# Four row scalings of the second layer on ScalarE, and an earlier gather of expert rows

**Profile.** One profiled execution on the slowest core, in us unless ns is written; L12 is line 12 of the kernel. 1 busy time (PEld: TensorE's weight loads), 2 busy tenths in 40 slices (PEclk: granted clock), 3 DMA queues, 4 the chain that ended last, 5 costly groups with the idle time before them and its releaser, 6 DMA issues.

```text
span 1218.9 us, 19175 instructions
## 1 busy us (share of the span) xinstructions
PE 1062.5 (87%) x6753; PEld 676.0 (55%) x6753; DVE 955.7 (78%) x1490; ACT 622.3 (51%) x1111; POOL 305.6 (25%) x371
## 2 busy tenths in 40 slices
PE   6669989999777897789889997998998989999897
PEld 6457877788633443454554454464455446546454
DVE  6857988879468896799699889889979988665524
ACT  2637767665243542546545653645644553463632
POOL 2066545554121410420321042032014130100000
PEclk9669999999988897999899998999998999999999
DMA  7668767777237244326425533444642541230020
GB/s 183 210 191 261 223 208 233 234 232 213 81 92 146 88 122 88 114 80 126 109 90 121 129 105 96 103 115 118 119 123 90 123 107 37 36 71 29 17 48 18
DMA packets 96621, 150.24 MB, mean 123 GB/s; under 512 B 26536, under 2 KB 55536, under 8 KB 96464
## 3 DMA queue, kind: packets, MB, share of 16 engines
q1 hardware_dynamic: 73392, 72.33, 23.7%
q0 software_dynamic: 22976, 76.43, 21.2%
q10 hardware_dynamic: 160, 0.26, 0.1%
HBM read 124.33 MB, written 11.54 MB: 111 GB/s over the span
## 4 chain that ended last, share of the span: by engine, by line
PE 31%; DVE 22%; issue 8%; ACT 5%; DMA 3%; POOL 3%; SPq 0%; DVEq 0%; ACTq 0%; POOLq 0%
PE bank L1246 7%; DVE neg_max L1769 4%; DVE sc_state L298 3%; PE bank L1335 3%; ACT probs L1570 2%; PE bank L1275 2%; PE bank L1326 2%; POOL expert_out L1723 2%; PE bank L1252 2%; PE bank L1294 2%; DMA q_all<-turned_rows 2%; PE bank L1340 1%; DVE sc_y L315 1%; PE bank L1330 1%; DVE sc_ub L308 1%
## 5 line engine op out<-in xcount | busy, mean ns | idle before, releaser
L1570 ACT ACTIVATE probs<-bank 128x1024 f32<-128x1024 f32 (+1 forms) x192 | 169.2, 881 | 239.9 <-PE bank L1252 178.3
L1769 DVE TENSOR_REDUCE neg_max<-bank 128x2 f32<-128x1024 f32 (+3 forms) x256 | 202.8, 813 | 101.6 <-PE bank L1252 65.9
L1246 PE MATMUL bank<-q_all,kk 49*128 49x512 f32 (+3 forms) x1024 | 198.1, 486 | 35.2 <-ACT probs L1570 27.0
L212 POOL DMA_DIRECT2D sc_bc_wide<-scan_bc x128 | 73.1, 573 | 416.5 <-DVE sc_ub L291 220.7
L1246 PEld LDWEIGHTS bank<-q_all,kk 49*128 49x128 f32 x1024 | 85.5, 192 | 135.9 <-ACT probs L1570 63.1
L779 PE MATMUL bank<-xcol,wst 128*128 128x256 f32 x624 | 149.8, 384 | 0.6 <-ACT xcol L841 0.6
L298 DVE TENSOR_TENSOR_SCAN sc_state<-sc_a,sc_ub 128x1024 f32<-128x1024 f32 x64 | 145.9, 2280 | 0.0
L1294 PE MATMUL bank<-kr,q_all 48*128 48x512 f32 (+3 forms) x512 | 111.9, 472 | 27.9 <-DVE neg_max L1769 26.4
L900 POOL DMA_INDIRECT xrow<-sorted_in,token_of x78 | 103.4, 1326 | 118.2 <-PE bank L766 64.0
L779 PEld LDWEIGHTS bank<-xcol,wst 128*128 128x128 f32 x624 | 114.2, 193 | 13.6 <-issue 0.9
L925 DVE SCALAR_TENSOR_TENSOR hid<-bank,wst,gel 128x256 f32<-128x256 f32 x156 | 67.4, 474 | 37.9 <-issue 24.5
(11 more groups left out here) (312 smaller groups left out, 1765.8 us busy)
## 6 DMA issues: line engine op xcount, KB each, us to landing
sc_bc_wide<-scan_bc POOLq DMA_DIRECT2D x128, 512.0 KB, 5.0
wst<-in_wexp SPq DMA_DIRECT2D x39, 512.0 KB, 4.3
rec_wide<-head_recips SPq DMA_DIRECT2D x31, 256.0 KB
p_t<-gates_turned SPq DMA_DIRECT2D x14, 512.0 KB, 6.1
q_all<-p_t SPq DMA_DIRECT2D x48, 128.0 KB, 4.8
q_all<-q_kind SPq DMA_DIRECT2D x46, 128.0 KB, 4.3
sorted_out<-xrow SPq DMA_DIRECT2D x7, 640.0 KB, 6.4
rows_all<-in_x SPq DMA_DIRECT2D x8, 256.0 KB, 5.2
```

The source lines that it names most:

```text
L1246: mm(bank[1][:, par, at:at + n], kk[rows, b % 2, kt * P:(kt + 1) * P], q_all[rows, quad // 2 % 3, pair, kt * P:L].bitcast(F32), start=(at ...
L1570: af(probs[:, slot % RING, :, 0:width], bank[1][:, :, 0:width], ACT.Exp, scale=0.125).then_inc(s["p_ready"], 1)
L1769: last = v.tensor_reduce(neg_max[:, quad % 2, pr:4:2, i], bank[0][:, :, at:at + (i + 1) * P], AX, ALU.max, negate=True)
```

**Starting point.**

| | us |
|---|---|
| median of 3 runs | 1221.0 (1219.41 to 1221.23) |
| profiled execution, its own time | 1220.68 |
| profiled execution, span | 1218.9 |
| TensorE matmul busy | 1062.5 (87%) |
| VectorE busy | 955.7 (78%) |
| ScalarE busy | 622.3 (51%) |
| GpSimd busy | 305.6 (25%) |

**Task.**

```python
x = L0_attn_x                                  # (8, 512, 128)
xn = _layernorm(x, axis=-1)
s = _L0_attn_ref(xn, ...)                      # selective scan, 16 states
g = _silu(_L0_ffn_ref(xn, ...))                # two of eight experts a row, weighed by their gates
x = x + s * g
xn = _layernorm(x, axis=-1)                    # "norm":  (x - mean) * rstd
s = _L1_attn_ref(xn, WQ, WK, WV)               # causal softmax attention, one head
#  _L1_ffn_ref(xn, ...):
#    x = xn + _attention(_rmsnorm(xn, w_ln1), ...)   # "scale": xn times one factor a row; 16 heads
#    h = _rmsnorm(x, w_ln2)                          # "scale2": x times one factor a row
#    return x + _moe(h, ...)                         # one shared and two of eight experts
g = _silu(_L1_ffn_ref(xn, ...))
return x + s * g
```

**Modification.** Four scalings with one factor a row are made by ScalarE, one activation for each 128 x 128 tile with the factor as `scale`: the first half of the expert combination (in a slot of its own, -23, instead of -22 on VectorE), the norm, the scaling of the first RMS norm and that of the second. The norm becomes `x * rstd + shift`, and VectorE makes `shift = -mean * rstd` for the four tiles in one operation. The first sequence keeps the old form of the first three, the last sequence that of the second RMS norm. The gather of expert rows moves from slot -25 to slot -27.

```diff
 WHEN = dict(
-    gather=-25, fetch=-23, combine=-22, silu0=-21, end0=-20, roots=-20, norm=-19, turn_xn=-18, scale=-18, turn_xr=-17,
+    gather=-27, fetch=-23, weigh_first=-23, combine=-22, silu0=-21, end0=-20, roots=-20, norm=-19, turn_xn=-18, scale=-18, turn_xr=-17,
...
# in ScalarE's program
+                    if (b := due(slot, "weigh_first")) is not None and b >= 1:
+                        act.wait_ge(rows_gathered, 16 * 2 * J * b)
+                        for j in range(J):
+                            last = af(expert_out[:, 0, j, :], expert_out[:, 0, j, :], ACT.Copy, scale=t["gate2"][:, 0, b * J + j:b * J + j + 1])
+                        last.then_inc(s["half0_ready"], 1)
...
+                    if (b := due(slot, "norm")) is not None and b >= 1:
+                        act.wait_ge(s["shift_ready"], b)
+                        if b >= ROWS_KEPT:
+                            act.wait_ge(s["x2_ready"], b - ROWS_KEPT + 1)
+                        for j in range(J):
+                            last = af(xn[:, b % ROWS_KEPT, j, :], xt[:, b % 3, j, :], ACT.Identity, scale=rstd[:, j:j + 1], bias=shift[:, j:j + 1])
+                        last.then_inc(s["xn_ready"], 1)
+                    if (b := due(slot, "scale")) is not None and b >= 1:
+                        act.wait_ge(s["xn_ready"], b + 1)
+                        act.wait_ge(s["rrms_ready"], b + 1)
+                        for j in range(J):
+                            last = af(xr[:, j, :], xn[:, b % ROWS_KEPT, j, :], ACT.Copy, scale=rrms[:, j:j + 1])
+                        last.then_inc(s["xr_ready"], 1)
+                    if (b := due(slot, "scale2")) is not None and b < B - 1:
+                        act.wait_ge(s["rrms2_ready"], b + 1)
+                        if b >= 1:
+                            act.wait_ge(s["stored"], 16 * b)
+                        for j in range(J):
+                            last = af(xm_of(b)[:, j, :], x2_of(b)[:, j, :], ACT.Copy, scale=rrms2[:, j:j + 1])
+                        last.then_inc(s["xm_ready"], 1)
...
# in VectorE's program
                     elif (b := due(slot, "combine")) is not None:
                         dve.wait_ge(rows_gathered, 16 * 2 * J * b)
-                        for j in range(J):
-                            last = v.tensor_scalar(expert_out[:, 0, j, :], expert_out[:, 0, j, :], t["gate2"][:, 0, b * J + j:b * J + j + 1],
-                                                   None, ALU.mult)
-                        link(last)
+                        dve.wait_ge(s["half0_ready"], b)
...
                     if (b := due(slot, "norm")) is not None:
                         dve.wait_ge(s["rstd_ready"], b + 1)
-                        if b >= ROWS_KEPT:
-                            dve.wait_ge(s["x2_ready"], b - ROWS_KEPT + 1)
-                        for j in range(J):
-                            last = v.tensor_scalar(xn[:, b % ROWS_KEPT, j, :], xt[:, b % 3, j, :], mv[:, j, 0:1], rstd[:, j:j + 1],
-                                                   ALU.subtract, ALU.mult)
-                        last.then_inc(s["xn_ready"], 1)
-                    if (b := due(slot, "scale")) is not None:
+                        if b >= 1:
+                            v.scalar_tensor_tensor(shift[:], mv[:, :, 0], -1.0, rstd[:], ALU.mult, ALU.mult).then_inc(s["shift_ready"], 1)
+                        else:
...
+                    if (b := due(slot, "scale")) == 0:
                         dve.wait_ge(s["xn_ready"], b + 1)
                         dve.wait_ge(s["rrms_ready"], b + 1)
                         v.tensor_tensor(xr[:], xn[:, b % ROWS_KEPT, :, :], rrms[:].unsqueeze(2).to_broadcast([P, J, P]), ALU.mult).then_inc(s["xr_ready"], 1)
-                    if (b := due(slot, "scale2")) is not None:
+                    if (b := due(slot, "scale2")) == B - 1:
...
-                        if 1 <= b < B - 1:
-                            dve.wait_ge(s["stored"], 16 * b)
                         v.tensor_tensor(xm_of(b), x2_of(b), rrms2[:].unsqueeze(2).to_broadcast([P, J, P]), ALU.mult).then_inc(s["xm_ready"], 1)
```

More of the change, by code:

```diff
@@ L1017, in layer1 @@
         xn_t, xr_t = sb("xn_t", [P, L]), sb("xr_t", [P, L])
-        stats, mv = sb("stats", [P, J, 6]), sb("mv", [P, J, 2])
+        stats, mv, shift = sb("stats", [P, J, 6]), sb("mv", [P, J, 2]), sb("shift", [P, J])
         spread2, rstd, rrms = sb("spread2", [P, J]), sb("rstd", [P, J]), sb("rrms", [P, J])
@@ L1061, in layer1 @@
                  "gates_psum gates_t_ready gates_out gates_in g1_psum silu1_ready u1_psum hm1_ready hm_ready moe_psum moe_ready tanh_ready "
-                 "out_ready stored dve_chain pool_chain moe0_parts tanh0_parts grow_parts pick_ready")
+                 "out_ready stored dve_chain pool_chain moe0_parts tanh0_parts grow_parts pick_ready half0_ready shift_ready")
         s = dict(zip(names.split(), sems_of_stage(" ".join("l1_" + n for n in names.split()), own, taken)))
@@ L1880, in _ @@
                         dve.wait_ge(s["rstd_ready"], b + 1)
-                        if b >= ROWS_KEPT:
-                            dve.wait_ge(s["x2_ready"], b - ROWS_KEPT + 1)
-                        for j in range(J):
-                            last = v.tensor_scalar(xn[:, b % ROWS_KEPT, j, :], xt[:, b % 3, j, :], mv[:, j, 0:1], rstd[:, j:j + 1],
-                                                   ALU.subtract, ALU.mult)
-                        last.then_inc(s["xn_ready"], 1)
-                    if (b := due(slot, "scale")) is not None:
+                        if b >= 1:
+                            v.scalar_tensor_tensor(shift[:], mv[:, :, 0], -1.0, rstd[:], ALU.mult, ALU.mult).then_inc(s["shift_ready"], 1)
+                        else:
+                            for j in range(J):
+                                last = v.tensor_scalar(xn[:, b, j, :], xt[:, b, j, :], mv[:, j, 0:1], rstd[:, j:j + 1],
+                                                       ALU.subtract, ALU.mult)
+                            last.then_inc(s["xn_ready"], 1)
+                    if (b := due(slot, "scale")) == 0:
                         dve.wait_ge(s["xn_ready"], b + 1)
```

**Effect.** The kernel now needs 1.2% less time.

| | before, us | after, us |
|---|---|---|
| median | 1220.2 (4 runs, 1218.5 to 1221.2) | 1204.0 (4 runs, 1200.6 to 1212.8) |
| ratio after to before | | 0.9879 (95%: 0.9844 to 0.9914) |
| profiled execution, own time | 1220.68 | 1200.57 |
| profiled execution, span | 1218.9 | 1198.8 |

The change makes the kernel 1.2% faster: 14.8 us by the ratio, 16.2 us by the medians, and by its interval 10 to 19 us. The profiled execution after is the fastest of its four, so the two traces lie 20 us apart, somewhat more than the medians.

The account below looks back on a forecast made before the run. VectorE's chain was taken to bound the norm and projection slots, with TensorE nearly full: 14.4 us plus 2.5 us for the gather is 16.9, about two thirds kept, 1221 - 11 = 1210 us, 8 in 10 between 1201 and 1219.

Parts of the forecast that it names:

- 7 x (2.25 - 0.2) us on the chain: VectorE's norm and projection slots: 2.25 us a sequence leave the chain, one 128x4 operation of 0.2 us returns; 14.4 us.
- 2.5 us for the gather: Before the weighing: the earlier gather can end VectorE's one wait of 2.5 us.
- the cut of a third: Of 16.9 us about two thirds, 11 us, kept, as TensorE becomes the limit and handing over to ScalarE costs latency.
- Weighing: On VectorE's part of the chain: moving it to ScalarE takes off 0.80 us a sequence.
- Norm: On VectorE's part of the chain: moving it takes off 0.85 us a sequence; VectorE gets one 128x4 operation, 0.2 us.
- Second RMS scaling: On VectorE's part of the chain: moving it to ScalarE takes off 0.60 us a sequence.
- The cost of ScalarE's operations: On ScalarE: 16 added operations of 128x128, near 0.3 us each by the squares, 4.7 us a sequence.
- ScalarE's room: Before the fp32r copy ScalarE waits about 4 us a sequence for VectorE's key; the second scaling can fill that.
- The strongest case for the other side: ScalarE's norm waits for VectorE's shift, exponentials come 3 us later a sequence: about 1227 us; chance of slower 0.13.

**Why the prediction was right, and where its division was off.**

**The main cause of the 15 us is time taken off VectorE in slots where the chain of waits runs over it.** With ScalarE's scalings kept, but VectorE made to do all four once more into a tile nobody reads, the kernel took 1221.8 us, as much as the kernel before (ratio 1.0003, 0.9983 to 1.0022): VectorE's 23.6 us of added work cost 17.7 us, of which an unknown part may be the clock (a median of 0.940 granted, against 0.945). In the other direction the change takes 20.0 us off VectorE (955.7 to 935.7) and the median falls by 16.2.

**The time and the way to it.** The forecast was 1210 us, from 7 x (2.25 - 0.2) us on the chain and 2.5 us for the gather, 16.9 in sum, of which two thirds were kept because TensorE would take over and the hand-over would cost. The measured 1204.0 us lies in the range of 1201 to 1219. The gain's interval, 10 to 19 us, holds the whole sum and the two thirds, so whether the cut of a third was right these times don't say; it was a guess and not worked out.

**The division among the parts.** The forecast gave each moved scaling what it had on the chain: weighing 0.80, norm 0.85, second RMS scaling 0.60 us a sequence, less 0.2 for the shift. Whole-kernel times are too coarse for such parts, but the stretch from the first VectorE operation of the combination to the making of the key (`kk`), each taken by the start of its first operation, repeats itself within hundredths of a microsecond in most sequences. Its pieces, us, medians over the seven sequences of each trace:

```
kernel                                        combination to   statistics   norm     us of the
                                              statistics       to norm      to key   whole kernel
before                                        9.28             3.51         11.28    1220.2
weighing and gather alone                     8.37             3.51         11.26    1210.8
second RMS scaling alone                      9.28             3.51         10.85    1218.1
norm and both RMS scalings, not the weighing  9.28             3.70         10.51    1215.8
changed, norm and first RMS scaling undone    8.37             3.51         10.85    1207.1
changed                                       8.36             3.70         10.51    1204.0
changed, norm and scaling one operation each  8.37             3.70          9.83    1197.2
```

- *Weighing*, 5.6 us by the sum: 0.92 us a sequence in the table, 6.4 in seven. As whole kernels, weighing and gather alone measured 9.6 us (ratio 0.9921, 0.9890 to 0.9952), nearly two thirds of the gain, against 5.6 + 2.5 = 8.1 by the sum. VectorE's own rows around the combination shrink from 1.97 to 1.09 us, since the weighed half is there when it begins and nothing has to wait for the first operation's end.
- *Norm*, 7 x (0.85 - 0.2) = 4.6 us by the sum. This is the term that was too large. The sum counted what VectorE loses and put no price on ScalarE's norm apart from the third taken off the whole. The table has norm and first RMS scaling together: the norm begins 0.19 us later, for the hand-over of the shift, and the way from it to the key is 0.34 us shorter, 0.15 us a sequence or about 1 us in seven. With both back on VectorE the whole kernel took 1207.1 us against 1204.0 (ratio 0.9890 against 0.9879), which agrees but by itself also allows more. The reason is that ScalarE's time is dear in the same place: its norm (1.25 us) and first RMS scaling (1.27 us) are on the chain of after, with exponentials and the copy of the turned rows behind them, and with one 128x512 operation in place of four for each of the two, which leaves out the factors of three tiles in four, ScalarE's time there fell by 9.7 us and the kernel to 1197.2 us.
- *Second RMS scaling*, 4.2 us by the sum: 0.43 us a sequence in the table, 2.6 us in six (the first of the seven has none in this stretch). Alone it measured 0.9980 (0.9952 to 1.0007), 2.4 us with 0 and 5.9 inside the interval.
- The three come to about 10 us in this stretch. The other 5 us of the gain lie outside it and are not assigned to a part. The whole-kernel times add up (9.6 us for weighing and gather, 5.2 us for the other three scalings without them, 14.8 for the whole change), within intervals of some 3 us each.

**The gather.** Credited with 2.5 us, it gives nothing measurable by itself (0.9994, 0.9971 to 1.0017), though up to 3.5 us is not excluded. It is needed all the same: with the gather at its old place and the weighing moved a slot ahead the kernel took 1234.2 us, 30 us more than the changed kernel. ScalarE waited 31.1 us for the rows, up to 8.0 at a time, with decays and exponentials queued behind the wait. In that trace's first sequence GpSimd's gather stood behind a load of scan rows that waited for VectorE, took 10.9 us to issue and 2.5 to land. The forecast counted the gather as the end of one wait and not as the condition for moving the weighing; as the change brings both, the omission cost it nothing.

**The cost of ScalarE's operations.** They were estimated at 0.3 us from the squares, 4.7 us a sequence. Those with one factor a row took 0.39 us and those with a factor and an addend a row 0.48, some 6.6 us of durations a sequence; but neighbours overlap, four took 1.28 and 1.65 us, and ScalarE's busy time rose by 33.4 us in all, 4.8 a sequence, so the estimate held for busy time. The Trainium skill, "ScalarE: Activation LUTs", section "What ACT_TABLE_LOAD costs", gives 186 ns + 0.833 ns an element with immediate operands, 93 ns more for each operand that is a pointer to one value a partition, and an overlap of 93 ns: 293, 386 and 479 ns for 128 elements. The traces agree: 298, 391 and 482 ns, and four in 1.28 and 1.65 us are an overlap of 95 and 93 ns.

**ScalarE's room.** The forecast let the second scaling fill ScalarE's wait for VectorE's key, about 4 us a sequence (23.5 over 5, so 4.7). That wait fell from 32.0 to 20.0 us over seven sequences, as forecast, while a new one of 21.5 us for the shift came ahead of the norm.

**The strongest case for the other side**, ScalarE's norm holding back the exponentials, was a real mechanism: it ate most of the norm's gain. But it did not outweigh the rest, since the weighing, which is the largest part of the gain, waits for next to nothing when the gather comes early (0.7 us in seven sequences).

**The clock is not the cause.** The profiled runs suggest it (some 72 us at 1.2 GHz before and 43 after, between 400 and 1,052 us, from windows of 4 us). But the median granted clock of the timed runs is 0.945 in both kernels, and the changed kernel with the weighing one slot later had a median of 0.945 and took 1206.5 us. Multiplications that kept TensorE busy in VectorE's slots raised the clock to 0.957 and the time was 1206.2 us; they lengthened these slots themselves, so what the higher clock gave back is not separated there.

**What to carry to other kernels.**

Where two engines both stand on the chain, as VectorE and ScalarE did here around the norm, expect of a piece that moves only the difference of their times there, less the hand-over; and the receiving engine's waits block everything behind them in its order; so move first the pieces whose inputs are ready early, as the weighing was once the gather came sooner. Split such a change by parts before keeping it: here one of four moved operations, with its gather, brought nearly two thirds of the gain, and two together brought 1 to 3 us. Where whole-kernel times are too coarse for that, compare the length of the one repeating stretch that the part touches. On ScalarE count operations, not elements alone: four of 128x128 with pointer operands took 1.28 to 1.65 us where one of 128x512 takes 0.72 to 0.81.

**What was not expected.**

- The same kernel spreads over 12 us from run to run on one core (1213.5 to 1225.9 us in 29 runs of the kernel before), and in the traces the falls of the clock to its lower level come at other places each time. The gather-only kernel gained 6.6 us in one sequence of its trace against that of before and lost 4.4 in another where the granted clock was 0.63. A single pair of traces, here 20 us apart, would have put the gain too high, and over two fifths of it into one sequence.
- TensorE took 112 added 128x512 multiplications, 0.38 us each by the profile, 42 us in sum. Its busy time rose by only 17.4 us (1051.1 to 1068.5), since multiplications overlap, and the median by 2 us, which is inside the noise: here busy time overstated how full TensorE was.
- The eight gathers of a sequence cost GpSimd 0.95 us each where undisturbed, with 0.30 us between them and 2.5 us until they have landed, and single ones up to 2.9 us.
